# A transformer layer on eight cores: projection matmuls redistributed over the steps of an attention unit, VectorE's order in the unit changed, the output projection started before the last units are turned, and the last output tile split

**Trace summary.** How to read it: one execution, slowest core, us unless ns; L and a number is a source line. 1 busy time by engine, 2 the same in 40 slices (tenths; PEclk the granted TensorE clock), 3 DMA queues, 4 the chain that set the end, 5 groups by cost and what they waited for, 6 DMA issues and landing times.

```text
span 2920.3 us, 41364 instructions; the slowest of 8 cores (2915.9 to 2920.3 us)
## 1 busy us (share of the span) xinstructions
PE 2866.3 (98%) x16352; PEld 1422.9 (49%) x16352; DVE 835.1 (29%) x1358; ACT 832.6 (29%) x788; POOL 166.7 (6%) x320
## 2 busy tenths in 40 slices
PE   6999999999999999999999999999999999999999
PEld 2455666666665444444444444444444444444444
DVE  5446555565553675311011011011011011011001
ACT  4557777777785111200100100100100100100100
POOL 0000000000000000000000000000000000000000
PEclk9999999999999999999999999999999999999999
DMA  9310000000024478444444444479444444444455
GB/s 217 100 23 9 16 9 16 10 15 16 9 62 114 79 160 194 77 75 80 73 79 74 78 77 75 79 149 230 78 78 76 76 79 73 79 74 78 77 111 130
DMA packets 61673, 233.83 MB, mean 80 GB/s; under 512 B 6832, under 2 KB 7088, under 8 KB 59440
## 3 DMA queue, kind: packets, MB, share of 16 engines
q0 software_dynamic: 44928, 163.60, 34.6%
q1 hardware_dynamic: 14112, 59.12, 6.3%
q10 hardware_dynamic: 2448, 8.47, 0.7%
HBM read 369.57 MB, written 25.17 MB: 135 GB/s over the span
## 4 chain that ended last, share of the span: by engine, by line
PE 95%; DVE 2%; issue 1%; ACT 1%; DMA 1%; DVEq 0%; ACTq 0%
PE psD L1291 30%; PE psSS L1312 15%; PE psS L1312 15%; PE psD L1161 8%; PE pv L899 7%; PE sc L860 7%; PE psQ L877 6%; PE psk L469 2%; PE psvt L488 2%; ACT pr L968 1%; DVE pr L982 1%; PE psN L358 1%; PE psT L916 1%; PE psS L447 0%; PE psSS L453 0%
## 5 line engine op out<-in xcount | busy, mean ns | idle before, releaser
L1291 PE MATMUL psD<-xb,w_bf 128*128 128x512 bf16 x4096 | 885.5, 379 | 0.0
L1291 PEld LDWEIGHTS psD<-xb,w_bf 128*128 128x128 bf16 x4096 | 400.8, 98 | 483.6 <-issue 0.6
L1330 ACT ACTIVATE hblk<-psD,small_s 128x1024 bf16<-128x1024 f32 x128 | 142.6, 1114 | 1504.2 <-PE psD L1291 1504.2
L1312 PE MATMUL psS<-hblk,w_bf 128*128 128x512 bf16 x2048 | 452.5, 379 | 0.0
L1312 PE MATMUL psSS<-hblk,w_bf 128*128 128x512 bf16 x2048 | 452.5, 379 | 0.0
L899 PEld LDWEIGHTS pv<-v,pr 128*128 128x128 bf16 x4096 | 271.3, 97 | 123.5 <-issue 22.6
L899 PE MATMUL pv<-v,pr 128*128 128x129 bf16 x4096 | 320.4, 220 | 10.0 <-DVE on L1016 9.6
L1312 PEld LDWEIGHTS psS<-hblk,w_bf 128*128 128x128 bf16 x2048 | 200.6, 98 | 241.5
L1312 PEld LDWEIGHTS psSS<-hblk,w_bf 128*128 128x128 bf16 x2048 | 200.2, 98 | 241.8
L968 ACT ACTIVATE pr<-sc,up_b 128x1024 bf16<-128x1024 f32 x256 | 281.9, 1114 | 106.7 <-PE sc L860 106.6
L1355 DVE TENSOR_TENSOR r1acc<-psS,r1acc 128x1024 f32<-128x1024 f32 x48 | 58.8, 1224 | 885.2 <-PE psS L1312 885.2
(11 more groups left out here) (99 smaller groups left out, 1151.2 us busy)
## 6 DMA issues: line engine op xcount, KB each, us to landing
w_bf<-p_t POOLq DMA_DIRECT2D x256, 512.0 KB, 5.3
xst<-x_t SPq DMA_DIRECT2D x16, 1024.0 KB, 11.6
w_bf<-wo_t POOLq DMA_DIRECT2D x32, 512.0 KB, 5.6
outT<-r1b SPq DMA_DIRECT2D x32, 512.0 KB, 8.1
w_bf<-wq_t POOLq DMA_DIRECT2D x16, 512.0 KB, 5.3
r1acc<-xT SPq DMA_DIRECT2D x16, 512.0 KB, 19.0
r1b<-xT SPq DMA_DIRECT2D x16, 512.0 KB, 8.9
r1T<-r1b ACTq DMA_DIRECT2D x16, 512.0 KB, 7.9
```

The costliest lines, as they stand in the source:

```text
L1291: last = t.matmul(psh[n % 2][:, ns * 512:(ns + 1) * 512], tile(w)[:, c * 128:(c + 1) * 128], xn2_cols(hf, c, ns), start=(c == 0), stop=(c ...
L1312: last = t.matmul(pso2[n % 2][:, ns * 512:(ns + 1) * 512], tile(w)[:, hc * 128:(hc + 1) * 128], hblk[:, o:o + 512], start=(hc == 0), stop= ...
L1330: a.activation(hblk[:, hc * TH:(hc + 1) * TH], psh[n % 2][:], AF.Gelu, bias=b1f[:, k:k + 1]).then_inc(h_gelu)
```

**Starting point.**

| what | value |
|---|---|
| time, median of 3 runs | 2921.26 us (2921.06 to 2921.84) |
| profiled execution: time, span of its slowest core | 2921.85 us, 2920.3 us |
| TensorE matmul busy | 2866.3 us (98%) |
| VectorE, ScalarE busy | 835.1 us, 832.6 us (29% each) |
| granted TensorE clock, per core | 0.997 to 0.999 |
| TensorE busy of 150 to 500 us | 341.26 us |
| TensorE busy of 500 to 1000 us | 483.50 us |
| one exponential on ScalarE (128 x 1024) | 1.11 us, 512 of them |
| last VectorE operation (128 x 1024) | starts at 2915.97 us, takes 1.28 us |

**Reference program.**

```python
q = (x @ wq.T + bq).reshape(B, T, H, D)      # k, v: 4 heads
q = q * cos_q + _rotate_half(q) * sin_q      # k likewise
scores = jnp.einsum('btkgd,bskd->bkgts', qg, k) * scale
mask = jnp.tril(jnp.ones((T, T)))
scores = scores + mask[None, None, None]     # added, so every key counts
p = jax.nn.softmax(scores, axis=-1)
out = jnp.einsum('bkgts,bskd->btkgd', p, v).reshape(B, T, C) @ wo.T + bo
...
x = x + attention(_layernorm(x))
h = gelu(_layernorm(x) @ proj1.T + proj1_bias)
x = x + h @ proj2.T + proj2_bias
```

**Change tried.** The projection's 16 matmuls of a unit lie in steps 2 to 6 and not 2 to 7. On VectorE the rotation moves from step 0 of the next unit to step 7 of its own, ahead of that step's mask; the norms' maximum in step 6 goes ahead of that step's mask; and in query block 0 the mask of step 1 is done in step 2, behind the row normalisation. The output projection starts when two fewer units have been turned; the last unit is turned behind its first tile. The last output tile is computed, summed and stored in two halves of 512 tokens.

```diff
-        FILL = [0, 0, 3, 4, 3, 2, 2, 2]
+        FILL = [0, 0, 3, 5, 3, 3, 2, 0]
...
-                turn(NU - 1)
...
-                    if p == 0 and u >= 1 and u - 1 + PRE < NU:
-                        rotate(u - 1)
+                    if p == 7 and u + PRE < NU:
+                        rotate(u)
+                    if p == 6 and 1 <= u and u - 1 + PRE < NU:
+                        i = u - 1 + PRE
+                        largest(v, norm_q[i], i % 16)
                     if p == 0 and u >= 2:
                         columns_out(u - 2)
                     if p == LAG - 1 and u >= 1:
                         rows_out(u - 1)
-                    if g < STEPS and mixed(g):
+                    if p == 2 and b == 0 and g < STEPS:
+                        mask(g - 1)
+                    if g < STEPS and mixed(g) and not (p == 1 and b == 0):
                         mask(g)
...
-                    if p == 6 and u >= 1 and u - 1 + PRE < NU:
-                        i = u - 1 + PRE
-                        largest(v, norm_q[i], i % 16)
...
-            t.wait_ge(att_out, NU)
+            t.wait_ge(att_out, NU - 2)
             for n in range(NWO):
                 hf, i = divmod(n, NC_)
                 w = W_O + n
+                if n == 1:
+                    turn(t, NU - 1)
+                if n == NC_:
+                    t.wait_ge(att_out, NU)
                 tile_in(t, w)
...
+                        if n == N_LAST:
+                            for ns in range(2):
+                                for hc in range(HB):
+                                    o = hc * TH + ns * 512
+                                    last = t.matmul(
+                                        pso2[n % 2][:, ns * 512:
+                                                    (ns + 1) * 512],
+                                        tile(w)[:, hc * 128:(hc + 1) * 128],
+                                        hblk[:, o:o + 512],
+                                        start=(hc == 0), stop=(hc == HB - 1))
+                                last.then_inc(o_half)
+                            continue
...
-            o_sum(v, 2 * NHB * NC_ - 1)
+            for ns in range(2):
+                sl = slice(ns * 512, (ns + 1) * 512)
+                v.wait_ge(o_half, ns + 1)
+                v.scalar_tensor_tensor(
+                    out=r1b[k % 3][:, sl], in0=pso2[N_LAST % 2][:, sl],
+                    scalar=b2f[:, NC_ - 1:NC_],
+                    in1=r1acc[:, cols + ns * 512:cols + (ns + 1) * 512],
+                    op0=ALU.add, op1=ALU.add).then_inc(o_acc)
...
+                if k == 2 * NC_ - 1:
+                    for ns in range(2):
+                        t0 = TH + ns * 512
+                        sync.wait_ge(o_acc, N_LAST + 1 + ns)
+                        sync.dma_start(
+                            out=outT[i * 128:(i + 1) * 128, t0:t0 + 512],
+                            in_=r1b[k % 3][:, ns * 512:(ns + 1) * 512]
+                        ).then_inc(o_end[ns], 16)
+                    continue
```

More of the change, by code:

```diff
@@ L846, in build_nc, with turn @@
             psQ = psC.enter_context(nc.psum_tensor("psQ", [128, 512], F32))
+            def turn(t, u):
+                t.wait_ge(pv_norm, 2 * u + 2)
+                if u >= 1:
+                    t.wait_ge(att_out, u)
+                t.wait_ge(nrm_max, norms_before[min(u + 2, NU)])
+                for qt in range(4):
+                    last = t.transpose(psT[:, qt * 128:(qt + 1) * 128],
+                                       on[u % 2][:, qt * 128:
+                                                 (qt + 1) * 128], ident[:])
+                last.then_inc(onT_mm)
             @block.tensor
@@ L908, in values @@
                         last.then_inc(pv_mm)
[L910 to L919, removed]
                 t.wait_ge(pre_out, NPRE)
@@ L932, in _ @@
                     if p == 0 and u >= 2:
-                        turn(u - 2)
+                        turn(t, u - 2)
                     if p > 2 and u + PRE < NU and fill(u)[p] > 0:
@@ L1080, in build_nc @@
         o_acc = sem("o_acc")
+        N_LAST = 2 * NHB * NC_ - 1
+        o_half = sem("o_half")
+        o_end = [sem("o_end0"), sem("o_end1")]
         o_st = [sem(f"o_st{i}") for i in range(3)]
@@ L1372, in _ @@
             o_sum(v, 2 * NHB * NC_ - 2)
-            o_sum(v, 2 * NHB * NC_ - 1)
+            k, cols = 2 * NC_ - 1, (NC_ - 1) * TH
+            v.wait_ge(o_st[k % 3], 16 * (k // 3))
+            for ns in range(2):
[6 more added lines that the diff above has]
+                    op0=ALU.add, op1=ALU.add).then_inc(o_acc)
         @block.sync
@@ L1394, in _ @@
             for k in range(3):
-                sync.wait_ge(o_st[k], 16 * ((2 * NC_ - 1 - k) // 3 + 1))
+                sync.wait_ge(o_st[k], 16 * ((2 * NC_ - 2 - k) // 3 + 1))
+            for ns in range(2):
+                sync.wait_ge(o_end[ns], 16)
     return nc
```

**Predicted.** The prediction took TensorE to bound the attention stage and the whole kernel. Its terms, 9 - 4 + 2.8 + 1.2 = 9 us, gave just over 2912 us; as some charge may be absorbed it said 2911 us, range 2903 to 2917.

**Outcome.** About level: a run takes 0.41% less time than it did.

The changed kernel took 2909.82 us (median of 23 runs, lowest 2907.97), the kernel before beside it 2923.25 us (lowest 2921.06): a ratio of 0.9959, 95% interval 0.9949 to 0.997, or about 12 us less.

The account below looks back on a forecast made before the run.

Parts of the forecast that it names:

- the waits of psQ: First query blocks of heads: psQ's 14 waits for the rotated block (9.3 us) end, as do pv's there for normalised rows.
- That not all would come back, because mask 7 would now stand behind the rotation: Units ending on masks (query block 3): the last step's mask follows the rotation, a new wait of about 1.1 us per head.
- About 0.65 us saved in each of those 14 units, 9 us: Border of two heads, step 6 to next unit's step 3: 8.9 us for 9.8, about 0.65 us saved 14 times.
- A charge of 0.09 us in each of 44 units for three steps in a row without projection, 4 us: Other 44 units: ScalarE's exponentials (1.04 us apart) are slower than TensorE's 0.89 us, costing 0.09 us each, 4 us.
- About 2.8 us for the earlier output projection: Start of output projection: no wait for the last two turns (1.6 and 0.8 us), with issue gaps about 2.8 us.
- About 1.2 us for the last tile in halves: Kernel's end: halves shorten the last VectorE operation (1.28 us) and the last store by an estimated 1.2 us.
- The way to the other side: Attention units: mask 7 waits longer than counted, three light steps lose 0.3 us per unit; gain eaten, 2925 us.

**Why the prediction was right.**

The prediction was 2911 us, faster; the measured time is 2909.82 us. The two times lie closer than the two gains: 10 us were forecast from a kernel before at 2921.26 us, about 12 us were measured, beside a kernel before at 2923.25 us. The main cause of the outcome: at the border of two heads, where VectorE had two masks, a rotation and two row operations on its list, TensorE lost 1.8 us in each of 14 units, the first query block of heads 1 to 14 (12.90 us against 11.06 for the others), and after the change still 1.2 us (12.27 against 11.11). The change replaced three stalls (at the transposes, at psQ and at pv) by one shorter one, the wait for mask 7, the mask of the last step of the unit ahead. That took 9.2 us out of the 14 units; with the earlier output projection and the shorter tail, less what the steps without projection cost, it makes the 12 us.

- **That the waits of psQ** (the tile of the projection, waiting for the rotation) **and of pv** (the tile of the values, waiting for the normalised rows) **would end** held. The 9.3 us of psQ left the list; of the 9.6 us of pv the 6.4 us in these 14 units went, and the 2.4 us that stayed (2.6 on core 5) lie in the last six units, which have no projection matmuls to cover the normalisation.
- **That not all would come back, because mask 7 would now stand behind the rotation** held, and this is the term that decided the size. A wait of about 1.1 us once a head was forecast; the trace has 14.1 us in 15 places, of which 0.4 was there before, so 0.98 us in each of 14 on average. That it cost this much, and hid no other limit, is shown by leaving out that mask: the attention stage went from 715.44 to 701.80 us, 13.6 us less, and the wait left the list. The place of the rotation itself was tested by putting it behind the mask: the wait moved back to psQ at 1.3 us a head, and the attention stage took 5.2 us more.
- **About 0.65 us saved in each of those 14 units, 9 us**: the mean after the first two heads is 0.63 us (12.90 less 12.27), and all 14 save 9.2 us: 1.0 to 1.3 us each in heads 1, 5 and 9, and 0.53 to 0.59 us in the other eleven. The prediction gave the rotation and the deferred mask the credit, and named the norms' maximum only as what brings the values forward; the shares are others. In the eleven, the place of the rotation is worth 0.26 to 0.27 us each, lost again with the rotation put behind the mask. Another 0.25 us lies in step 0 (1.38 to 1.13), and stays with the rotation put behind the mask. Before the change the transposes of an earlier unit started there only after the norms' maximum, which stood behind mask 6 and ended at 559.03 us (core 3):

```profile
558.35 0.68 DVE L368 TENSOR_REDUCE norms<-psN 128x1 f32<-128x512 f32 x1
559.14 0.24 PEld L916 LDWEIGHTS psT<-ident_s,on 128*128 128x128 bf16 x4 [0.57 <-issue]
```

That the maximum's new place ahead of the mask saved this part is read from these times and not tested alone. The deferred mask matters in four units only: with it put back, attention took 2.7 us more, 0.5 to 0.7 us in the first blocks of heads 1, 5, 9 and 15 and under 0.1 us in the others.
- **A charge of 0.09 us in each of 44 units for three steps in a row without projection, 4 us**: the mechanism held, the charge was too large. Of the 42 units of the other blocks that have a projection (from the third unit on) 37 grew by 0.05 to 0.08 us, and all 42 together by 2.2 us, since three (block 2 of heads 1, 5 and 9) lost a wait of 0.3 us each for a norms' maximum and became 0.15 us shorter. A step without projection takes TensorE 0.89 us, and an exponential comes every 1.01 us; step 1 grew from 0.89 to 0.96 us. With the exponential of step 0 cut to three quarters (0.89 us for 1.11) step 1 was back at 0.89 and attention 2.7 us shorter. The page "ScalarE: Activation LUTs" of the Trainium skill (section What ACT_TABLE_LOAD costs) gives about 280 ns plus 0.833 ns a column for an operation whose bias is read from a tile, as here, so by estimate 1.13 us at 1024 columns and 0.92 at 768; the trace has 1.11 and 0.89, slightly less.
- **About 2.8 us for the earlier output projection**: with only the two ends changed the attention stage was 2.9 us shorter and the output projection 0.23 us longer, for the transposes that now stand in it: 2.7 us.
- **About 1.2 us for the last tile in halves**: from the last matmul to the end it is 1.6 us less (4.86 to 3.26). The halves gave the 1.2 us, and a pause that was not forecast gave the rest. The last chain of both kernels on core 5 (start, duration, what):

```profile
2911.12 0.02 DVEq L1342
2911.14 0.40 issue
2911.54 1.28 DVE r1b L1346
```

```profile
2900.31 0.02 DVEq L1404
2900.33 0.04 issue
2900.37 0.75 DVE r1b L1405
```

The first fence is the kernel before, the second the changed one. The operation is 0.53 us shorter and the store behind it ends 2.4 us after it where it took 3.1 (spans of 2915.9 and 2903.5 us): 1.2 us. The operation also starts 0.36 us sooner after its wait. This part was luck: a pause of 0.41 us is still there in the changed kernel, but ahead of the first half's operation, while TensorE computes the second half.
- **The way to the other side**, mask 7 waiting longer and 0.3 us lost in every unit, did not come: the wait was 0.98 us, and the steps lost 0.05 to 0.08 us in most units.

As measured the terms come to 12.0 us (9.2 in the heads' first blocks, less 2.2 in the light steps, 0.7 saved in the first block of head 15, which was not forecast, 2.7 and 1.6 at the ends) where the prediction's sum was 9 and its forecast 10; core 5's span is 12.4 us shorter, of which 0.2 us lies ahead of the attention units. The three larger misses (1.8 us too much charged for the light steps, 0.7 us in head 15, 0.4 us of the pause) all lie on one side.

**What to carry to other kernels.**

When an operation on an in-order engine is moved ahead, list what it now stands in front of, and when each of those is asked for: here the moved rotation kept the mask behind it waiting for 2.5 us, 1.0 us of which became TensorE's wait; with that mask left out the unit that follows took 11.3 us and not 12.3, so the wait ate more than half of what the new order could bring (12.9 to 11.3 us). Compute such a stall from start times in one timeline, consumer's request against producer's end, not from the sum of listed waits: the sums say what may vanish, not what takes its place. And where steps of light matmul work follow each other, compare them with the slower partner's pace over all of them: two were covered, the third was not.

**What was not expected of the hardware.**

- The listed waits understate a stall of TensorE. Before the change a unit of query block 0 took 1.8 us more than the others (0.27 in step 0, 0.82 in step 2, 0.77 in step 3), while the list holds 0.66 us at psQ (9.3 us in 14) and about 0.46 us at pv for it (6.4 us in 14; the rest of the 9.6 us lies in the last six units). In step 0 the delay shows only as the idle weight load above, with no releaser named. Step times, from start to start of the same matmul, gave the true size.
- One VectorE operation near the end of its program starts late, whatever its size and the order of its waits. In the kernel before, 31 of the 32 operations of the line that ends the program started 0.04 to 0.06 us after their second wait was met, and the last 0.40 us after it. It shows in the idle time ahead of the last two (core 5):

```profile
2904.28 1.28 DVE L1346 SCALAR_TENSOR_TENSOR r1b<-psS,small_s,r1acc 128x1024 f32<-128x1024 f32 x1 [5.62 <-PE psS L1312]
2911.54 1.28 DVE L1346 SCALAR_TENSOR_TENSOR r1b<-psSS,small_s,r1acc 128x1024 f32<-128x1024 f32 x1 [5.98 <-PE psSS L1312]
```

In the changed kernel, which has the two waits in the other order, the first half's operation started 0.41 us after them, and the second half's 0.04 us after its one wait. With 14 of the masks left out, VectorE has 28 instructions fewer on record (each mask and its wait), and both halves' operations started after 0.04 us. The first half's operation in the changed kernel and then without those masks (core 5):

```profile
2897.29 0.75 DVE L1405 SCALAR_TENSOR_TENSOR r1b<-psSS,small_s,r1acc 128x512 f32<-128x512 f32 x1 [2.47 <-PE psSS L1326]
```

```profile
2885.44 0.75 DVE L1408 SCALAR_TENSOR_TENSOR r1b<-psSS,small_s,r1acc 128x512 f32<-128x512 f32 x1 [2.10 <-PE psSS L1329]
```

Wherever the pause is, it stands ahead of the same place in VectorE's program, its 2876th instruction on record, waits counted. What makes it is open.
